# Two opening blocks folded into the first stage of a hybrid transformer block, with loads in order of first use

**Trace summary.** How to read it: one execution, slowest core, us unless ns; L and a number is a source line. 1 busy time by engine, 2 the same in 40 slices (tenths; PEclk the granted TensorE clock), 3 DMA queues, 4 the chain that set the end, 5 groups by cost and what they waited for, 6 DMA issues and landing times. The chain is left out here.

```text
span 629.1 us, 8447 instructions; the slowest of 8 cores (619.1 to 629.1 us)
## 1 busy us (share of the span) xinstructions
PE 483.5 (77%) x2642; PEld 319.5 (51%) x2642; DVE 427.1 (68%) x1028; ACT 219.8 (35%) x499; POOL 273.5 (43%) x408
## 2 busy tenths in 40 slices
PE   1567778887887779997891236999999988679985
PEld 1457677777785445664450112544444324456653
DVE  0478998988766489898474242888677731588961
ACT  2433245234113211223353003556656783212111
POOL 3268788777564175688552030000010021375542
PEclk9756687678768689999796576999999997889998
DMA  8910000000000300000039995000000000000000
GB/s 249 225 33 1 1 1 1 1 1 1 2 1 1 68 0 1 1 1 1 1 100 132 169 139 62 3 2 3 1 1 2 2 2 0 2 1 17 18 17 18
DMA packets 15756, 20.08 MB, mean 32 GB/s; under 512 B 1312, under 2 KB 14496, under 8 KB 15648
## 3 DMA queue, kind: packets, MB, share of 16 engines
q1 hardware_dynamic: 14800, 16.39, 11.7%
q0 software_dynamic: 912, 3.15, 3.6%
HBM read 15.27 MB, written 4.19 MB: 31 GB/s over the span
## 5 line engine op out<-in xcount | busy, mean ns | idle before, releaser
L1872 DVE TENSOR_REDUCE att_maxes<-att_MX 128x1 f32<-128x512 f32 (+3 forms) x192 | 94.1, 549 | 51.3 <-PE att_MX L2012 44.6
L1985 ACT ACTIVATE att_PT<-att_ST 128x512 f32<-128x512 f32 (+3 forms) x192 | 83.7, 493 | 54.4 <-PE att_ST L2045 43.2
L2009 PE MATMUL att_MX<-att_KT,att_QT 128*128 128x512 bf16 (+3 forms) x192 | 62.4, 345 | 23.9 <-DMA att_KT<-att_spread 19.4
L2042 PE MATMUL att_ST<-att_QT,att_KT 128*128 128x512 bf16 (+3 forms) x192 | 62.1, 336 | 16.5 <-DMA att_QT<-att_max_rows 13.9
L1454 PE MATMUL gla_score_ps<-gla_qq,gla_kk 128*128 128x64 f32 x224 | 51.1, 359 | 10.8 <-POOL gla_ks L1180 7.6
L1948 POOL TENSOR_TENSOR x_all<-x_all,att_w_bo 128x256 f32<-128x256 f32 x8 | 5.8, 724 | 117.7 <-DVE x_all L1907 117.5
L1454 PEld LDWEIGHTS gla_score_ps<-gla_qq,gla_kk 128*128 128x128 f32 x224 | 48.7, 268 | 15.1 <-issue 9.0
L661 PE MATMUL ffn_shared_ps<-wdT,ffn_hqT 128*128 128x256 f32 x192 | 51.1, 411 | 1.9 <-ACT ffn_hqT L536 1.9
L661 PEld LDWEIGHTS ffn_shared_ps<-wdT,ffn_hqT 128*128 128x128 f32 x192 | 37.2, 204 | 18.5 <-issue 9.2
L559 PE MATMUL ffn_gate_ps<-wgT,ffn_xqT 128*128 128x352 f32 x128 | 45.3, 501 | 0.9 <-ACT ffn_xqT L542 0.9
L2009 PEld LDWEIGHTS att_MX<-att_KT,att_QT 128*128 128x128 bf16 x192 | 19.1, 100 | 52.3 <-DMA att_KT<-att_spread 19.8
(11 more groups left out here) (222 smaller groups left out, 1161.9 us busy)
## 6 DMA issues: line engine op xcount, KB each, us to landing
att_spread<-att_part SPq DMA_DIRECT2D x2, 1536.0 KB, 13.1
att_KT<-att_spread SPq DMA_DIRECT2D x6, 256.0 KB, 18.2
att_KT<-att_spread POOLq DMA_DIRECT2D x6, 256.0 KB, 17.8
x_all<-x SPq DMA_DIRECT2D x1, 1024.0 KB, 6.5
att_KT<-const_fills SPq DMA_DIRECT2D x1, 1024.0 KB, 11.9
att_QT<-const_fills SPq DMA_DIRECT2D x1, 1024.0 KB, 7.6
out<-x_all SPq DMA_DIRECT2D x8, 128.0 KB, 1.7
att_QT<-att_spread SPq DMA_DIRECT2D x1, 768.0 KB, 9.6
```

The source lines that it names most:

```text
L1872: VE.tensor_reduce(maxes[:, ph, hh, i % HALF_TILES, half:half + 1], MX[:, u % UNIT_RING, 0:unit_keys(i, half)[0]], AX.X, ALU.max).then_inc ...
L1985: A(PT[:, m % 2, hh, cs:QHALF], ST[:, (GROUP * m + hh) % SCORE_RING, cs:QHALF], ACT.Exp, scale=SCALE_B).then_inc(done["exp"], 1)
L2009: last = mm(MX[:, u % UNIT_RING, 0:keys], QT[:, PHASES[ph][0], h, at:at + P], KT[:, h, k_first:k_first + keys], start=True, stop=not masked)
L2042: last = mm(ST[:, n % SCORE_RING, cs:QHALF], KT[:, h, kt * P:(kt + 1) * P], QT[:, qh, h, cs:QHALF], start=True, stop=not diag)
```

**Old kernel.**

| what | before |
|---|---|
| time, median of 3 runs | 633.29 us (632.17 to 634.33) |
| span of the profiled execution, slowest core | 629.1 us (the cores: 619.1 to 629.1) |
| busy, share of the span | PE 77%, VectorE 68%, GpSimd 43%, ScalarE 35% |
| 0 to 20 us: PE, VectorE busy | 5.47 us, 1.45 us |
| 20 to 45 us: PE, VectorE busy | 13.33 us, 16.14 us |
| 45 to 80 us: PE, VectorE busy | 26.86 us, 31.18 us |
| granted TensorE clock, 0-20, 20-45, 45-80 us | 1.00, 0.64, 0.65 |
| DMA share, 0-20, 20-45, 45-80 us | 0.88, 0.49, 0.00 |

**Reference program.**

```python
x = x + gla(layernorm(x))        # gated linear attention, 2 heads of 128
x = x + ffn(layernorm(x))        # 256 -> 704 -> 256, operands rounded to FP4 in blocks of 16
x = x + attention(layernorm(x))  # causal softmax attention, 16 heads of 16, rotary angles
x = x + ffn(layernorm(x))        # the same ffn weights

def gla(x):
    q, k, v = silu(x @ wq), sigmoid(x @ wk), x @ wv
    f = 1 - k
    theta = cumsum(sign(f - 0.5)) * PI
    q, k = [q cos, q sin], [k cos, k sin]          # by theta
    S = S * f + k v^T ; out = (q * scale) S         # a scan over the tokens
    out = layernorm(out * sigmoid(x @ wg1 @ wg2)) * norm_w
    return out @ wo

def ffn(x):
    xq = fp4(x); gate, up = xq @ fp4(w_gate).T, xq @ fp4(w_up).T
    return fp4(silu(gate) * up) @ fp4(w_down).T
```

**Change tried.** Both opening blocks go. Their constants are filled at the head of GpSimd's stream in the first stage (`constants`), and VectorE copies the identity at the head of its own; each first user of a constant waits for the count `made`, `eye` or `ident`. SyncE's stream of the first stage issues all loads, in a new order: the identity, the first two tiles of x, wq, wk, wv, wg1, wg2, then the rows of gate and of up, each with its tail, the other six tiles of x, the rows of down, the level masks, norm and wo, the score masks and the weights of the attention. x, the weights of the linear attention and the feed-forward rows get a semaphore for each group, and the first user of each group waits for that group alone. The arithmetic of the pipeline and its order in each engine's stream are the same.

```diff
+MADE = 7
...
-        with nc.Block() as setup:
-            @setup.gpsimd
...
-            @setup.vector
...
         def _(sp):
+            for dst, src, loaded in loads["first"]:
+                sp.dma_start(dst, src).then_inc(loaded, 16)
+            sp.wait_ge(done["zeroed"], 2)
+            for dst, src, loaded in loads["rows_first"]:
+                sp.dma_start(dst, src).then_inc(loaded, 16)
             sp.dma_start(mask[:], loads["level_masks"]).then_inc(done["mask"], 16)
...
-                if j == 0:
-                    dve.wait_ge(loads["x"], 16)
+                if j in loads["x"]:
+                    dve.wait_ge(loads["x"][j], 16)
...
-                if n == 0:
-                    dve.wait_ge(loads["rows"], 5 * 16)
+                if n in loads["rows"]:
+                    dve.wait_ge(*loads["rows"][n])
...
+            dve.wait_ge(loads["ident"], 16)
+            for hd in range(HEADS_A):
+                V.tensor_copy(eye2[:, hd, :], ident[:, :]).then_inc(done["eye"], 1)
             in_slots(slot, -2, tiles + 2, DEEP)
...
+            def constants():
+
+                for kept in loads["pads"]:
+                    G.memset(kept, 0.0).then_inc(done["zeroed"], 1)
+                G.memset(minus_half[:], -0.5).then_inc(done["made"], 1)
+                G.memset(ones[:], 1.0).then_inc(done["made"], 1)
+                G.memset(minus_one[:], -1.0).then_inc(done["made"], 1)
+                G.memset(turns[:], 0.0).then_inc(done["made"], 1)
+                G.memset(state[:], 0.0).then_inc(done["made"], 1)
+                G.memset(state_s[:], 0.0).then_inc(done["made"], 1)
+                pool.wait_ge(loads["ident"], 16)
+                G.tensor_copy(ident_b[:], ident[:]).then_inc(done["made"], 1)
...
+            constants()
             in_slots(slot, -2, tiles + 2, DEEP)
...
                 if j == 0:
-                    pe.wait_ge(loads["gla"], loads["gla_count"])
+                    pe.wait_ge(loads["gla"]["qk"], 2 * 16)
...
+                if j == 0:
+                    pe.wait_ge(loads["gla"]["vg"], 3 * 16)
...
-            with nc.Block() as block:
-                @block.gpsimd
...
-                @block.sync
...
+            first = [(mem["ident"][:], consts["ident"], ident_loaded), (x[:, 0:2, :], by_tile[:, 0:2, :], x_loaded[0])]
+            first += [(dst, src, gla_loaded[use]) for dst, src, use in gla_loads[0:5]]
...
+            weight_rows.insert(4, (x[:, 2:BATCH * CHUNKS, :], by_tile[:, 2:BATCH * CHUNKS, :], x_loaded[2]))
+            later = [(dst, src, gla_loaded[use]) for dst, src, use in gla_loads[5:]]
...
+            rows_of_piece = {0: (rows_loaded["gate"], 32), HK * D // WEIGHT_PIECE: (rows_loaded["up"], 32),
+                             2 * HK * D // WEIGHT_PIECE: (rows_loaded["down"], 16)}
```

More of the change, by code:

```diff
@@ L851, in product_pairs @@
             return products(p, i).rearrange("p (b a) -> p b a", a=2)
-        with nc.Block() as setup:
-            @setup.gpsimd
[L855 to L860, removed]
-            @setup.vector
-            def _(dve):
-                for hd in range(HEADS_A):
-                    nc.vector.tensor_copy(eye2[:, hd, :], ident[:, :])
         phase = ctx.enter_context(ExitStack())
@@ L911, in running_sums @@
                 dve.wait_ge(done["sign"], j + 1)
+                if j == 0:
+                    dve.wait_ge(done["made"], MADE)
                 if j >= 1:
@@ L962, in take_diagonal @@
                 dve.wait_ge(done["diag"], j + 1)
+                if j == 0:
+                    dve.wait_ge(done["eye"], HEADS_A)
                 if j >= DEEP:
@@ L1187, in minus_root @@
                 pool.wait_ge(done["%s_eps" % name], j + 1)
+                if j == 0:
+                    pool.wait_ge(done["made"], MADE)
                 G.tensor_tensor(out[:, p, :], out[:, p, :], minus_half[:, :],
@@ L1296, in weights_roundings @@
                 act.wait_ge(done["w_power"], n + 1)
+                if n == 0:
+                    act.wait_ge(done["made"], MADE)
                 magic = w_magic[:, n % 2, 0:piece(n)[2]]
@@ L1364, in output_out @@
                 act.wait_ge(done["o_turned"], j + 1)
+                if j == 0:
+                    act.wait_ge(loads["gla"]["out"], 2 * 16)
                 if j >= DEEP:
@@ L1420, in turn_x @@
                 pe.wait_ge(done["xn"], j + 1)
+                if j == 0:
+                    pe.wait_ge(loads["ident"], 16)
                 if j >= 5:
@@ L1460, in turn_keys @@
                 pe.wait_ge(done["ks%d" % NL], j + 1)
+                if j == 0:
+                    pe.wait_ge(done["made"], MADE)
                 if j >= 1:
@@ L2161, in hybrid_block @@
         ffn_w = [sb(n, list(s)) for n, s in ffn_shapes]
-        x_loaded, rows_loaded, ident_loaded = sem("x_loaded"), sem("rows_loaded"), sem("ident_loaded")
-        gla_loaded, att_loaded = sem("gla_loaded"), sem("att_loaded")
-        masks_loaded, zeroed, stored = sem("masks_loaded"), sem("zeroed"), sem("stored")
+        x_loaded, ident_loaded = {j: sem("x_loaded%d" % j) for j in (0, 2)}, sem("ident_loaded")
+        rows_loaded = {n: sem("rows_loaded_" + n) for n in ("gate", "up", "down")}
+        gla_loaded = {use: sem("gla_loaded_" + use) for use in ("qk", "vg", "out")}
+        att_loaded, masks_loaded, stored = sem("att_loaded"), sem("masks_loaded"), sem("stored")
         def by_rows(m):
@@ L2202, in hybrid_block @@
                  "o": early("gla_w_o", [P, KD, D]), "norm": early("gla_w_norm", [P, KD])}
-            gla_loads = [(w["qk"][:, 0], by_rows(a["wq"])), (w["qk"][:, 1], by_rows(a["wk"])),
-                         (w["v"][:], by_rows(a["wv"])), (w["g1"][:], by_rows(a["wg1"])),
-                         (w["g2"][:], a["wg2"]), (w["o"][:], by_rows(a["wo"])), (w["norm"][:], a["norm"])]
+            gla_loads = [(w["qk"][:, 0], by_rows(a["wq"]), "qk"), (w["qk"][:, 1], by_rows(a["wk"]), "qk"),
+                         (w["v"][:], by_rows(a["wv"]), "vg"), (w["g1"][:], by_rows(a["wg1"]), "vg"),
+                         (w["g2"][:], a["wg2"], "vg"), (w["norm"][:], a["norm"], "out"),
+                         (w["o"][:], by_rows(a["wo"]), "out")]
@@ L2230, in hybrid_block @@
-            full = (HK - 1) * P
[L2231 to L2237, removed]
+            full = (HK - 1) * P
@@ new lines, in hybrid_block @@
+            by_tile = x_in.rearrange("(c p) d -> p c d", p=P)
+            first = [(mem["ident"][:], consts["ident"], ident_loaded), (x[:, 0:2, :], by_tile[:, 0:2, :], x_loaded[0])]
+            first += [(dst, src, gla_loaded[use]) for dst, src, use in gla_loads[0:5]]
+            weight_rows = []
+            for t, (n, m) in enumerate((("gate", f["gate"]), ("up", f["up"]))):
+                weight_rows += [(rows[:, t * HK * D:(t * HK + HK - 1) * D].rearrange("p (r k) -> p r k", k=D),
+                                 m[0:full, :].rearrange("(r p) k -> p r k", p=P), rows_loaded[n]),
+                                (rows[0:tail, (t * HK + HK - 1) * D:(t + 1) * HK * D], m[full:INNER, :], rows_loaded[n])]
@@ L2238, in hybrid_block @@
+            weight_rows += [(rows[:, 2 * HK * D:].rearrange("p (r k) -> p r k", k=INNER), by_rows(f["down"]),
+                             rows_loaded["down"])]
+            weight_rows.insert(4, (x[:, 2:BATCH * CHUNKS, :], by_tile[:, 2:BATCH * CHUNKS, :], x_loaded[2]))
+            later = [(dst, src, gla_loaded[use]) for dst, src, use in gla_loads[5:]]
             later += [(masks[:, i, :], consts[n], masks_loaded) for i, n in enumerate(("mask_q", "mask_k"))]
             later += [(dst, src, att_loaded) for dst, src in att_loads]
+            rows_of_piece = {0: (rows_loaded["gate"], 32), HK * D // WEIGHT_PIECE: (rows_loaded["up"], 32),
+                             2 * HK * D // WEIGHT_PIECE: (rows_loaded["down"], 16)}
@@ L2240, in hybrid_block @@
             loads = {"masks": masks_loaded, "score_masks": masks,
-                     "later_counts": [(att_loaded, 16 * len(att_loads))], "x": x_loaded, "rows": rows_loaded,
-                     "gla": gla_loaded, "gla_count": 16 * len(gla_loads),
-                     "level_masks": consts["level_masks"], "later": later,
+                     "later_counts": [(att_loaded, 16 * len(att_loads))], "x": x_loaded, "rows": rows_of_piece,
+                     "gla": gla_loaded, "ident": ident_loaded,
@@ L2244, in hybrid_block @@
+                     "pads": [rows[:, (t * HK + HK - 1) * D:(t + 1) * HK * D] for t in range(2)],
+                     "level_masks": consts["level_masks"], "first": first, "rows_first": weight_rows,
+                     "later": later,
                      "fills": [consts["fills"][n:n + 1, :].to_broadcast([P - ROWS, HEADS_B * SEQ // 2])
```

**After the run.** The kernel now needs 1.0% less time.

The changed kernel took 626.79 us (median of 4 runs, 622.23 to 628.33) against 633.81 us for the kernel before in the same comparison: 7.0 us less, a ratio of 0.9895 with a 95% interval of 0.9856 to 0.9933. In a later comparison it took 620.90 us (619.71 to 623.10) against 633.22 us, a ratio of 0.9809 (0.9757 to 0.9861). Some executions of either kernel are longer because a pair of neighbouring cores, or a whole die of four, runs at a lower granted clock, and the ratios leave the longest of them out.

What follows compares the result with a forecast made beforehand. The prediction took the kernel to be bound, where the change acts, by the arrival of data. The first reduction starting 8.3 us earlier moves the whole pipeline: 633.3 - 8.3 is 625.0 us, range 621.0 to 629.0 us.

Steps and rivals of the forecast that it cites:

- The largest term, 8.3 us: First stage, VectorE: the first feed-forward weight reduction starts at 13.6 instead of 21.94 us, and all behind moves with it.
- the block's end at 8.26 us: Opening of the kernel: the second block lets VectorE take its first statistics only at 8.26 us.
- The 13.6 us: First stage after the change: projection ends near 12.4 us, query near 13.6 us, and the first weight reduction starts then.
- counter-case: First stage, 45 to 200 us: 12% lower granted clock over 126 us PE work costs 15 us; 0.03 for slower.
- gate land at 11.3 us: Load queue: gate's rows end at 2.1 MB, by the rates at 10 us, landed at 11.3, so the reduction need not wait.
- the queue's rates of core 3: Opening loads: rates read before the change, 0.33 MB moved by 3.8 us, used to time the loads after it.
- wq and wk in by 7 us: Opening loads: by the queue's rates both weights land by 7 us, ahead of the turned tile at 8.8 us.

**Why the prediction was right.**

The prediction said 625.0 us, 621.0 to 629.0, and the time was 626.79 us. Its mechanism held: the first reduction of the feed-forward weights no longer waits for all their rows, and everything behind it moves forward by as much. That the number came so close is in part luck. The largest term, 8.3 us, was too small, and a loss that the prediction had not seen, a lower granted clock on one pair of cores (in the profiled execution in the last feed-forward stage), took 3 to 6 us back in three of the four executions; the one without it took 622.23 us.

**The main cause.** VectorE runs its stream in order, and in the second slot of the first stage's pipeline it meets the first reduction of the feed-forward weights. Before, that reduction waited until all five loads of those weights had landed, the last of them at the end of some 5 MB; the chain of tiles behind it stood. In the changed kernel it starts at 13.9 us in the mean of the eight cores instead of 24.1 us, 10.3 us earlier, because the 0.7 MB of gate come right behind what the first tile needs and because the reduction waits for them alone. Everything behind moves with it: from that reduction to the end of the first stage the kernels before and after and five variants all took 178 to 180 us in the mean of the cores, the one whose reduction was held back to 58.0 us among them.

**Both the order and the split wait are needed.** With the new order and merged blocks but one wait for all feed-forward rows, the reduction started at 21.2 us, of the 10.3 us 2.9 were left, and the time was that of the kernel before within the measurement (ratio 0.9954, 0.9904 to 1.0005). With merged blocks and split waits but the old order it started at 23.5 us (ratio 0.9995, 0.9941 to 1.0049), since gate's last piece was still issued behind the rows of down. A wait on a part helps only if that part is ahead in the queue. How much the early two tiles of x give by themselves was not run; in the last of these kernels, which loads x whole, the query of the first tile started at 16.7 to 19.3 us, so by estimate the reduction could not have started before some 17 to 20 us, however early gate had come. The norm weights of 1 KB, which took 7.9 us to land before and 8.5 us after, show the queue: so small a load spends that time behind what was issued ahead of it. The Trainium skill, "DMA: Bandwidth & Descriptors", section "Queues, rings and completion order", says that each DMA engine consumes descriptors in ring order; the 7.9 and 8.5 us for 1 KB agree.

**The opening blocks.** The prediction counted the block's end at 8.26 us, where core 3 took its first statistics, among what bounds the opening. On four of the eight cores the statistics of the kernel before waited for x and not for the block. Merging the blocks alone moved nothing (first reduction 24.0 us, mean of the cores 625.3 us against 625.1 to 626.0): VectorE then waited for x itself, on core 5 for 6.7 us. Putting the blocks back into the changed kernel cost 0.75 us at the reduction (14.6 against 13.9 us). So the merge is worth under 1 us; the part of the change that carries the gain is the loads.

**The size: mis-sized by 2 us.** The prediction took the 21.94 us of core 3, the core that it read, for the start of the reduction before and put it at 13.6 us after, 8.3 us less. The 13.6 us were good (13.9 in the mean). But core 3 was the earliest of the eight cores before; the mean was 24.1 us and the latest 25.8, so the term measured 10.3 us. All of it arrives at the end, with about 1 us more, whose cause is not shown: in a later comparison the cores ended at 615.2 us in the mean of four executions against 626.5 us in six of the kernel before, 11.3 us less, with no lowered clock on any core in either. The time there was 620.90 us against 633.22, 12.3 us less and just under the range that was predicted. The carry holds in the mean only: core 3, with the earliest reduction before, was also the slowest core before (629.1 us), and with a reduction 7.25 us earlier it ended 11.2 us earlier.

**Where part of it went in the first comparison.** In three of the four executions behind the 626.79 us a pair of cores, 0 and 1 or 6 and 7, showed a mean clock of 0.82 to 0.84 while the others had 0.85 or more. In the profile, cores 0 and 1 had a granted clock of 0.81 for 50 us of the last feed-forward stage and ended at 622.5 us in the mean, 7 us after the other six. The metric is the slowest core, so this pair set the time. The prediction's counter-case had named a lower granted clock, but in the first stage: 12% less there, for a time of 640 us. That did not come: the granted clock was 0.73 to 0.75 on the eight cores before (45 to 200 us) and 0.74 to 0.76 after (35 to 190 us). The change does not bring the pair about: of 19 executions of the kernel before on one chip six had one pair at a mean of 0.81 to 0.83 and took 637.96 to 643.11 us, where the ten without any took 629.23 to 636.02 us, and three more had a whole die lowered. Whether the change makes it likelier is not settled. On that chip a pair or more, both cores under 0.84, was lowered in 12 of 16 executions of two variants with the new order and in 18 of 37 with the old one; in the later comparison, on another chip, in none of four of the changed kernel and in one of seven of the kernel before.

**What the prediction had wrong and lost little by.** It let gate land at 11.3 us, 2.3 us ahead of the reduction, which need not wait. On three of the eight cores the reduction did wait for gate, for 0.2 to 0.4 us, until 14.4 to 14.9 us. The working took the queue's rates of core 3 again, where 1.9 MB had moved by 9 us; the mean of the eight cores was 1.6 MB, before and after. It also had wq and wk in by 7 us; on core 1 wk landed at 8.9 us and the projection waited 1.77 us for it. So the margin was all but used up: on those three cores a later gate would have taken from the gain at once.

**What to carry to other kernels.**

When an in-order engine waits for a group of loads, look at how many bytes stand in the queue ahead of the last one, not at the size of what the wait is for: order the loads by first use and give each use its own semaphore, both together. Read such a wait, and the queue's rates, on all cores before you price it: one core put the reduction before at 21.9 us, the mean of eight at 24.1. When the metric is the slowest core, compare the cores that share a granted clock to find what the change itself did, and look for a lowered clock in every execution of both kernels, not in the profiled ones alone, before you put it down to the change.

**What the runs showed of the hardware.**

A granted clock of 0.81, between the levels of 0.50 and 1.00, appeared on a pair of neighbouring cores: on cores 0 and 1 for some 50 us late in the changed kernel (553 to 602 us), on cores 6 and 7, on and off, between 206 and 335 us in two variants, the one that waits for all rows together and the one that keeps the opening blocks. The matmuls of gate show it, first on core 1 and then on core 5, between 555 and 600 us (count, busy us, mean ns):

```profile
L559 PE MATMUL ffn_gate_ps<-wgT,ffn_xqT 128*128 128x352 f32 x32 | 12.7, 549 | 0.0
```

```profile
L559 PE MATMUL ffn_gate_ps<-wgT,ffn_xqT 128*128 128x352 f32 x32 | 10.5, 472 | 0.0
```

They take 16% longer. The Trainium skill, "TensorE: Matmul & The Clock Gate", section "Seeing it yourself", tells of a limiter at 13/16 of the clock (81.2%), which fits the 0.81, and says that it takes the whole die. In this profile it did not: from 560 to 600 us core 1 had 0.81 and core 3, on the same die, 0.99. Other executions had all four cores of a die lowered: one of the kernel with a semaphore for each group and the old order had cores 4 to 7 at a mean of 0.82, one of the kernel before had them at 0.73 to 0.74. Of these only the means over the execution are on record, so at which level they ran is not shown.

Waits for loads set the cores apart. The first reductions lay 3.9 us apart before, where all eight waited for rows, and 2.3 us after. They lay 0.35 us apart (14.33 to 14.68) with the new order and the opening blocks kept, where the block's end starts all cores' statistics at 5.89 to 5.93 us and none of the reductions waits for a load.
